# One block for three phases of a decoder layer, with work of the next phase placed inside the last steps of the one before

**Profiler page.** One profiled execution on the slowest core, in us unless ns is written; L12 is line 12 of the kernel. 1 busy time (PEld: TensorE's weight loads), 2 busy tenths in 40 slices (PEclk: granted clock), 3 DMA queues, 4 the chain that ended last, 5 costly groups with the idle time before them and its releaser, 6 DMA issues. The chain is left out here.

```text
span 1439.9 us, 20724 instructions
## 1 busy us (share of the span) xinstructions
PE 1343.1 (93%) x7056; PEld 881.1 (61%) x7056; DVE 956.8 (66%) x1806; ACT 807.9 (56%) x1062; POOL 621.9 (43%) x312
## 2 busy tenths in 40 slices
PE   6999768999999999999999999999999997699995
PEld 4777545566566656656665665666566563466663
DVE  6678736765666576566667646666764664599996
ACT  2334435665656566565656656565665654565653
POOL 3513003553545355354535535453553543343432
PEclk9999979999999999999999999999999999799998
DMA  5211220000100100010010001001000100111101
GB/s 175 96 58 47 72 91 1 1 1 1 61 1 1 60 0 0 0 60 0 0 60 0 0 0 60 0 0 60 0 0 0 45 1 15 31 43 44 44 15 44
DMA packets 25535, 42.85 MB, mean 30 GB/s; under 512 B 3441, under 2 KB 7937, under 8 KB 25489
## 3 DMA queue, kind: packets, MB, share of 16 engines
q1 hardware_dynamic: 24672, 39.10, 8.0%
q0 software_dynamic: 816, 3.15, 0.6%
HBM read 29.66 MB, written 12.58 MB: 29 GB/s over the span
## 5 line engine op out<-in xcount | busy, mean ns | idle before, releaser
L907 DVE CUSTOM_DVE_ANT_0 junk<-ps,mask 128x512 bf16<-128x512 f32 x512 | 319.7, 686 | 98.0 <-PE ps L1039 96.8
L729 POOL TENSOR_TENSOR acc<-prob 128x1024 f32<-128x1024 f32 x64 | 153.2, 2394 | 489.1 <-ACT prob L773 489.1
L773 ACT ACTIVATE prob<-ps,mcol 128x1024 f32<-128x1024 f32 x256 | 282.2, 1117 | 135.3 <-PE ps L1033 128.7
L732 POOL TENSOR_TENSOR acc<-acc,prob 128x1024 f32<-128x1024 f32 x128 | 303.9, 2374 | 11.5
L1054 PE MATMUL ps<-prob,v_b 128*64 128x512 f32 x1024 | 244.5, 598 | 0.0
L1054 PEld LDWEIGHTS ps<-prob,v_b 128*64 128x64 f32 x1024 | 67.7, 136 | 133.0 <-issue 109.5
L912 DVE TENSOR_TENSOR ps<-ps,recip 128x512 f32<-128x512 f32 x64 | 44.8, 699 | 155.0 <-ACT recip L788 155.0
L1253 POOL TENSOR_TENSOR relu<-relu 128x512 f32<-128x512 f32 x64 | 79.9, 1252 | 109.1 <-ACT relu L1294 108.9
L1031 PE MATMUL ps<-q_hi,k_hi 64*128 64x512 f32 x512 | 114.7, 443 | 4.1 <-ACT prob L773 1.6
L1039 PE MATMUL ps<-k_hi,q_hi 64*128 64x512 f32 x512 | 103.0, 397 | 4.5 <-DVE nmx L907 2.0
L786 ACT ACTIVATE recip<-ps 128x512 f32<-128x512 f32 x64 | 38.2, 598 | 115.4 <-PE ps L1062 115.4
(11 more groups left out here) (205 smaller groups left out, 2917.0 us busy)
## 6 DMA issues: line engine op xcount, KB each, us to landing
x_in<-in_xT SPq DMA_DIRECT2D x8, 512.0 KB, 3.6
x_scratch<-x_a SPq DMA_DIRECT2D x8, 512.0 KB, 2.8
raw<-x_scratch SPq DMA_DIRECT2D x8, 512.0 KB, 5.1
raw<-in_cT SPq DMA_DIRECT2D x8, 512.0 KB, 6.0
x_res<-x_scratch SPq DMA_DIRECT2D x8, 512.0 KB, 4.5
y_scratch<-y SPq DMA_DIRECT2D x8, 512.0 KB, 3.1
y_c<-y_scratch SPq DMA_DIRECT2D x8, 512.0 KB, 3.6
outT<-x SPq DMA_DIRECT2D x8, 512.0 KB, 2.7
```

The lines of the kernel that those rows point to most:

```text
L729: pool.tensor_tensor(total, prob[:, 0], prob[:, 1], ALU.add).then_inc(acc_out, 1)
L732: pool.tensor_tensor(total, total, prob[:, kt], ALU.add).then_inc(acc_out, 1)
L773: act.activation(prob[:, i].rearrange("p h t -> p (h t)"), SCORE[i % 2].rearrange("p h t -> p (h t)"), ACT.Exp, scale=SCALE, bias=mcol[:, ...
L907: dve.tensor_tensor_reduce(junk[:, t % 2, h], SMAX[t % 2][:, h], mask[:], -1.0, -LOWEST, ALU.add, ALU.min, nmx[:, t, h * DH:h * DH + 1]).t ...
```

**Starting point.**

- median of three runs: 1444.05 us (1442.32 to 1445.12)
- profiled execution, its own time: 1441.72 us
- its span in the trace: 1439.9 us
- granted TensorE clock, mean: 0.978
- busy: PE: 1343.1 us, 93%
- busy: PE weight loads: 881.1 us, 61%
- busy: DVE (VectorE): 956.8 us, 66%
- busy: ACT (ScalarE): 807.9 us, 56%
- busy: POOL (GpSimd): 621.9 us, 43%
- linear attention, cross attention, feed-forward: about 0 to 188, 191 to 1221, 1225 to 1440 us

**Reference program.**

```python
def linear_attention(x, W_q, W_k, W_v, W_g, W_o, log_decay):      # chunks of 32 tokens
    Q, K, V = x @ W_q.T, x @ W_k.T, x @ W_v.T
    decay = sigmoid(log_decay[0])
    mask = where(diff >= 0, decay ** diff, 0)                     # diff: row less column, 32 x 32
    S = einsum("bncd,bnkd->bnck", Qc, Kc) * mask
    O = einsum("bnck,bnkd->bncd", S, Vc).reshape(B, T, D)
    return sigmoid(x @ W_g.T) * O @ W_o.T + x

def cross_attention(q_in, k_in, v_in, key_mask, ...):             # 16 heads of 64
    qw, kw, vw = q_in @ Wq + bq, k_in @ Wk + bk, v_in @ Wv + bv
    a = softmax(where(key_mask, qw . kw / sqrt(64), -inf))
    return (a @ vw) @ Wo + bo

def feed_forward(x, ...):                                         # hidden 1024, ternary weights
    h = bitlinear(x, w_fc) + gate * (x @ v.T @ fast_b.T @ u.T)
    r = maximum(h, 0)
    return bitlinear(r * r, w_proj)

x = layernorm(x + linear_attention(x, ...))
x = layernorm(x + cross_attention(x, ctx, ctx, mask, ...))
x = layernorm(x + feed_forward(x, ...))
```

**Modification.** All phases now stand in one block, with one set of semaphores, so no engine waits for the others between phases. The end of linear attention is handed on as functions, and cross attention calls them in its own opening: TensorE makes the first two pairs' keys before the last batch's output projection, the queries after it, and puts the mean and variance matmuls between the first values. GpSimd rounds and splits the first batch's inputs and Wo (ScalarE and VectorE did), Wo has a tile of its own and is loaded at the start. Within the last batch of cross attention the feed-forward's weights are rounded and split and its first batch is loaded, normalised and split. The last pair's denominators, output projection and residual stand between the hidden tiles of the feed-forward's first batch. Banks of PSUM and the order of the tiles in SBUF are changed to allow this. The diff is cut to its core; shifts of indentation are not shown.

```diff
         ps = whole.enter_context(nc.psum_tensor("ps", [P, 8, T], F32))
+        block = whole.enter_context(nc.Block())
+        with ExitStack() as ctx:
+            f = FeedForward(ctx, sb, sem, c, ps)
         with ExitStack() as attention:
...
             c["raw"] = sb(attention, "raw", [P, 2, DK, T], F32)
+            c["wo"] = sb(attention, "wo", [P, PAIRS, D], F32)
...
-            c["bv"] = sb(attention, "bv", [P, PAIRS], F32)
             with ExitStack() as ctx:
+                la = linear_attention_phase(block, ctx, sb, sem, a, c, ps, x1_dram)
-                linear_attention_phase(nc, ctx, sb, a, c, ps, x1_dram)
             with ExitStack() as ctx:
+                ca = cross_attention_phase(block, ctx, sb, sem, a, c, ps, x1_dram, y2_dram, la, f)
+        ffn_phase(block, f, ca, c, sem, y2_dram, out)
...
+        sp.wait_ge(la.f_step, 3 * DK + DK)
+        load_masks(0)
+        la.store_last()
+        sp.wait_ge(la.qm_ps, 2 * B)
-            load(0)
-            sp.dma_start(wo, a["Wo"].rearrange("(k p) n -> p k n", p=P)).then_inc(wo_in, 16)
         load_residual(0)
+        sp.wait_ge(la.stored, 16 * B)
         next_load(1)
...
+        sp.wait_ge(x_split, B)
+        sp.wait_ge(c_split, B)
+        sp.wait_ge(stored, 32)
+        for b in range(2):
+            sp.dma_start(f.y2[:, b], batch_cols(y2_dram, b)).then_inc(f.y_in[b], 16)
-            sp.wait_ge(stored, 16 * (B - 2))
-            sp.dma_start(c["y2"][:, 0], batch_cols(y2_dram, 0)).then_inc(next_in, 16)
-            sp.wait_ge(next_in, 16)
         store(B - 1)
-            sp.wait_ge(stored, 16 * B)
...
+        def split_output_weight():
+            pool.wait_ge(wo_centred, 2)
+            pool.wait_ge(la.y_out, 2 * B)
+            pool.tensor_copy(wo_hi[:], wo[:]).then_inc(wo_split, 1)
+            pool.wait_ge(wo_split, 1)
+            pool.tensor_tensor(wo_lo[:], wo[:], f32(wo_hi[:]), ALU.subtract).then_inc(wo_split, 1)
...
+                if last and p == PAIRS - 2:
+                    pool.wait_ge(q_ps, PAIRS * B)
+                    f.ternary(pool)
         pool.memset(f32(nmx[:]), 0.0).then_inc(consts, 1)
         pool.memset(f32(ones_r[:]), 1.0).then_inc(consts, 1)
+        pool.wait_ge(la.raw_in, 32)
+        pool.tensor_copy(c_hi[:], raw_c).then_inc(c_rounded, 1)
+        split_c(0)
+        pool.tensor_copy(x_hi[:], raw_x).then_inc(x_rounded, 1)
+        split_x(0)
+        split_output_weight()
         batch(0, True, False)
...
+                if last and p == HALF - 2:
+                    f.norm2_square(act, 0, 0)
+                if last and p == PAIRS - 2:
+                    f.weights_hi(act)
-                        round_x(b + 1, False)
                 if not head:
                     reciprocal_estimate(g - 1, first and p == 1)
                 values_copied(g, p % 2, first and p < 2)
                 if nxt:
                     shift_row(g + 1)
+                if first and p == 1:
+                    act.wait_ge(la.stored, 16 * B)
                 if p > 0:
                     attended_hi(b, g - 1, p - 1, first)
                 elif not first:
                     attended_hi(b - 1, g - 1, PAIRS - 1, False)
+                if last and p == PAIRS - 2:
+                    f.norm2_root(act, 0, True)
                 if nxt2:
                     keys_hi(g + 2, p2)
                     if p == PAIRS - 3 and not last:
+                        round_c(b + 1)
-                            round_c(b + 1, False)
                     queries_hi(g + 2, p2)
                 if p == PAIRS - 1 and not last:
+                    act.wait_ge(pv_ps, PAIRS * (b + 1))
+                    values_out(b + 1, range(2 * NT))
-                        values_out(b + 1, False)
...
+        act.wait_ge(la.vec_in, 16 * 5)
+        act.wait_ge(la.f_step, 3 * DK + DK)
-            round_c(0, True)
-            round_x(0, True)
         for g in range(2):
+            keys_hi(g, g, FIRST_KEY[g])
+        for g in range(2):
+            queries_hi(g, g, FIRST_QUERY[g])
+        values_out(0, (0, 1, 2))
+        la.square_last()
+        values_out(0, (3, 4, 5))
+        la.deviation_last()
+        values_out(0, (6, 7))
-                keys_hi(g, g)
-                queries_hi(g, g)
-            values_out(0, True)
         shift_row(0)
-            act.wait_ge(wo_centred, 2)
-            act.activation(wo_hi[:], wo, ACT.Copy).then_inc(wo_split, 1)
-            act.wait_ge(wo_split, 2)
         batch(0, True, False)
         with act.Fori(1, B - 1) as b:
             batch(b, False, False)
         batch(B - 1, False, True)
+        def last_reciprocal():
             reciprocal_estimate(PAIRS * B - 1, False)
+        def last_attended():
             attended_hi(B - 1, PAIRS * B - 1, PAIRS - 1, False)
+        ca.last_reciprocal_estimate, ca.last_attended_hi = last_reciprocal, last_attended
...
+                if last and p == PAIRS - 2:
+                    f.weights_lo(dve, 0)
                 if not (first and p == 0):
                     reciprocal(g - 1)
                     normalise(g - 1, (p - 1) % PAIRS)
...
+                if last and p == HALF - 2:
+                    f.sum_squares2(dve, 0, True)
+                if last and p == PAIRS - 2:
+                    f.weights_lo(dve, 1)
+                    f.normalise2(dve, 0, 0)
+        dve.wait_ge(la.vec_in, 16 * 5)
+        for g in range(2):
+            keys_lo(g, g, FIRST_KEY[g])
+        la.finish_y_last()
+        la.normalise(B - 2)
+        for g in range(2):
+            queries_lo(g, g, FIRST_QUERY[g])
-            first_split()
         prepare_mask(0, True)
         prepare_mask_columns(0, True)
+        la.deviate_last()
+        dve.tensor_reduce(wo_sum[:], wo[:], AX.X, ALU.add).then_inc(wo_centred, 1)
+        la.normalise(B - 1)
-            for g in range(2):
-                keys_lo(g, g)
-                queries_lo(g, g)
-            dve.wait_ge(wo_in, 16)
-            dve.tensor_reduce(wo_sum[:], wo, AX.X, ALU.add).then_inc(wo_centred, 1)
         dve.wait_ge(wo_centred, 1)
+        dve.scalar_tensor_tensor(out=wo[:], in0=wo_sum[:].rearrange("p (k o) -> p k o", o=1).to_broadcast([P, PAIRS, D]),
+                                 scalar=-1.0 / D, in1=wo[:], op0=ALU.mult, op1=ALU.add).then_inc(wo_centred, 1)
-            dve.scalar_tensor_tensor(out=wo, in0=wo_sum[:].rearrange("p (k o) -> p k o", o=1).to_broadcast([P, PAIRS, D]),
-                                     scalar=-1.0 / D, in1=wo, op0=ALU.mult, op1=ALU.add).then_inc(wo_centred, 1)
         dve.wait_ge(bo_ps, 1)
+        dve.tensor_tensor(bo[:], c["bo"][:], ps[:, 1, 0:1].to_broadcast([P, DK]), ALU.subtract).then_inc(bo_centred, 1)
-            dve.tensor_tensor(bo[:], c["bo"][:], ps[:, 3, 0:1].to_broadcast([P, DK]), ALU.subtract).then_inc(bo_centred, 1)
         dve.wait_ge(bo_centred, 1)
         dve.wait_ge(consts, 2)
         negated_maxima(0, 0, 0)
-            dve.wait_ge(wo_split, 1)
-            dve.tensor_tensor(wo_lo[:], wo, f32(wo_hi[:]), ALU.subtract).then_inc(wo_split, 1)
         batch(0, True, False)
         dve.reg_mov(tiles_scored, NT * (per_pair(1, 0) + 1) + 1)
         with dve.Fori(1, B - 1) as b:
             batch(b, False, False)
         batch(B - 1, False, True)
+        def last_reciprocal():
             reciprocal(PAIRS * B - 1)
             normalise(PAIRS * B - 1, PAIRS - 1)
+        ca.last_reciprocal = last_reciprocal
+        ca.last_attended_lo = lambda: attended_lo(PAIRS * B - 1, PAIRS - 1)
+        ca.last_projected = lambda: projected_out(B - 1, 1, False)
-            attended_lo(PAIRS * B - 1, PAIRS - 1)
-            projected_out(B - 1, 1, False)
...
+                if last and p == PAIRS - 1:
+                    pe.wait_ge(f.rs2_out, 1)
                 key_scores(g, p, 1)
                 if nxt:
                     pe.wait_ge(q_lo_out, g + 2)
...
+                if last and p == PAIRS - 2:
+                    f.var2_first(pe)
                 if nxt:
                     maxima_to_row(g + 1)
                 if nxt2:
...
+        pe.wait_ge(la.stage_split, 2 * 2 * DK * 3)
+        pe.wait_ge(la.g_out, B)
+        for g in range(2):
+            keys(0, g, g, FIRST_KEY[g])
+        la.outputs_last()
+        pe.wait_ge(la.s_out, B)
         for g in range(2):
+            queries(0, g, g, FIRST_QUERY[g])
+        pe.wait_ge(la.vec_in, 16 * 5)
-                if g:
-                    pe.wait_ge(k_lo_out, g)
-                keys(0, g, g)
...
         for m in range(DK):
+            mm = pe.matmul(ps[:, 1, 0:1], c["mean_w"][:], c["bo"][:, m:m + 1], start=(m == 0), stop=(m == DK - 1))
-                mm = pe.matmul(ps[:, 3, 0:1], c["mean_w"][:], c["bo"][:, m:m + 1], start=(m == 0), stop=(m == DK - 1))
         mm.then_inc(bo_ps, 1)
+        pe.wait_ge(la.y_out, 2 * B)
+        values(0, (0, 1))
+        la.mean_last()
+        values(0, (2, 3, 4))
+        la.variance_last()
+        values(0, (5, 6, 7))
-            values(0)
```

(201 more changed lines are left out.)

2090 lines of the change are left out of this document (974 added, 1116 removed).

**Estimate beforehand.** TensorE was taken to bound the long middle but mostly wait at the two seams. Savings of 20 to 21 us and about 25 us make some 45: 1444 less 45 is 1399 us, range 1389 to 1412.

**Effect.** Change in run time: -2.9%.

The changed kernel takes 1402.32 us (median of four runs, 1400.76 to 1403.6) against 1444.31 us for the kernel before (1442.32 to 1445.12). The ratio is 0.9714, with a 95% interval of 0.9702 to 0.9726: 42.0 us less, where 45 were forecast and the range was 1389 to 1412.

A forecast was written before the change was run, and what follows sets the result against it.

The forecast's parts named there:

- First seam: From the last output projection of linear attention to the first key scores: 47.3 us becomes 27 us, saving 20 to 21 us.
- set the pace: VectorE paces the opening up to the first key scores: low parts, last residual, two normalisations, centring of Wo, then maxima.
- Second seam: From the last weighted values to the first hidden tile: the 31.2 us gap goes, saving about 25 us net.
- the last pairs: End of cross attention: ScalarE and VectorE work plus waiting for the first norm before a score tile cost 4 us together.
- the last pair's reciprocal, projection and residual inside the first feed-forward batch, 4 to 5 us: Tail work of cross attention moved into the feed-forward's first batch: claimed to cost 4 to 5 us there.
- the 1.5 us for the half clock given back: Feed-forward's start: the first hidden tile follows the weighted values directly at full clock, giving back 1.5 us more.
- The steady feed-forward: Rest of the feed-forward: keeps its pace, VectorE busy 97.6 of 100 us, so the gain is neither lost nor grown.
- The rival: In-order queues block each other at both seams, returning all 45 us and a few more: 1450 us; chance of slower 0.02.

**Why the prediction was right in its sum, and where its terms missed.**

**The main cause.** The kernel got 42.0 us faster because the two seams between the phases lost their idle time: 16.7 us because the engines no longer wait at a phase's end for each other and for the last store, and 14.0 us because the next phase's work is interleaved with the tail. With the work of TensorE, ScalarE and VectorE at both seams put back in turn in one block, the kernel took 1416.27 us against 1402.32 us. With a wait of these three engines for the last store added at both seams, it took 1432.96 us. Of the other 11 us to the kernel before, 4.9 come from nothing but the new order of the cross attention's tiles in SBUF (the kernel before with only that took 1439.12 us against 1443.97 us on the same chip). The last 6.2 us (1439.12 less 1432.96) are what is left. In the traces 3.8 of them lie at the two seams (1.6 and 2.2 us), where the merge also brought inputs and weights loaded earlier and the first batch split ahead on GpSimd. That these are the cause is not shown; they were not run one by one.

**What bounds the kernel at the change: right.** The prediction held that TensorE mostly waits at the seams, for the block to end, for splits, and for a norm that goes engine by engine, and that no arithmetic goes away. Of the 38.1 us between the two traces, TensorE's busy time fell by only 7.7 us, and its idle time by 30.4.

**First seam: right in size.** The prediction gave it 20 to 21 us, from the last batch's projection to the first key scores in 27 us. The traces have 19.4 us from the last batch's attention to the first key scores (55.7 to 36.3 us), and 27.7 us from the projection's end at 176.6 to the scores at 204.35. VectorE did set the pace as forecast: the last step of the centring of Wo (2.28 us) ended at 197.3, and only then did the maxima start, while TensorE waited 4.68 us for them. The prediction said less of why the gain is there. It put it to the new order; the runs give the new order 6.5 us (1408.82 us with this seam alone in turn; 8.3 us in the traces). The greater part is there with the seam in turn. There the wait for the last store is worth 9.4 us in the traces (53.8 us for the seam with it and 44.4 without).

**Second seam: the gap right, two terms wrong.** The 31.2 us between the last weighted values and the first hidden tile went completely (-0.1 us after), as forecast, and the last pairs cost 4.1 us (984.0 us for the 64 pairs, against 979.9 us in the kernel before with only the tiles reordered), where 4 were taken off. The term that failed is "the last pair's reciprocal, projection and residual inside the first feed-forward batch, 4 to 5 us": that batch grew by 11.8 us, from 21.9 to 33.7. The added work was counted too small: the projection and the denominators alone are some 6.4 us of TensorE's time at full clock. And the order of one in-order queue was not counted. TensorE has the projection ahead of hidden tiles 6 and 7, waits 3.87 us in it for the last low part, does most of the rest of it at the half clock, and keeps ScalarE without a tile for 10.76 us. With the projection behind those two tiles the batch took 27.5 us and the kernel 1394.68 us, 7.6 us less. The other term is the 1.5 us for the half clock given back. They did come back where they were put: the first nine matmuls of that batch took 4.0 us before and 2.2 after. But the half clock returned behind the new waits, in the last pair, after 2.67 us of waiting for the first norm, and in that projection, where it cost some 2.7 us. So the seam gave 15.4 us (31.3 less 4.1 and 11.8) and not about 25 (the terms stated add up to 23.7 to 24.7).

**What the prediction did not have.** The 4.9 us from the tiles' places made up for half of that miss. The sum came within 3 us, then, with the second seam 10 us too large and a gain of 5 us left out. That closeness is in part luck, and the two traces, which differ by 38.1 us and not 42.0, lie further from 45. The steady feed-forward kept its pace, as was said: seven batches in 179.9 us against 179.3, VectorE busy for 97.62 of 100 us in both.

**The other side.** The rival had the in-order queues block each other at both seams until the whole gain was gone. GpSimd was not late for the keys: the first of them followed the last batch's attention with no wait. ScalarE was held by a norm once: in the last pair three steps of the first norm kept the first exponentials some 1.3 us behind their scores (1176.25 to 1177.57 us). A blocking of this kind did happen at the second seam, in TensorE's queue: the early place of the projection cost 7.6 us, and in the last pair TensorE waited 2.67 us for the first norm, beside a gain of 42.0 us.

**What to carry to other kernels.**

Before work is interleaved across a phase boundary, ask what the boundary alone costs: here a meeting of the engines that waits for the last store was worth 16.7 us at two seams, more than the interleaving as first built (14.0 us). With the projection in its better place the interleaving was worth 21.6 us (1416.27 less 1394.68). Where tail work is put into an engine's in-order queue, place it behind the instructions that others wait for, and trace the chain of the last operand it needs: the projection two tiles later was worth 7.6 us. And when a rewrite also moves tiles, measure the layout by itself, since it can stand in for a gain that the rewrite did not bring: here the new order alone was worth 4.9 us.

**What the runs showed of the hardware.**

- The spacing of matmuls of 512 columns with split float32 operands, each with its own 128x128 weights, depended on where the operands lie in SBUF: 233 ns from one value matmul to the next in the kernel before, 227 ns with nothing changed but the tiles' places (384 matmuls). Most of the key and query matmuls (768) went from between 232 and 237 ns to between 227 and 231 ns, and those of the output projection from between 228 and 230 ns to between 226 and 227 ns. The whole kernel became 4.9 us shorter. Scores with operands of 64 partitions stayed at 232 to 233 ns. What about the addresses does it is open; no run separated a tile's own start from its neighbours.
- The Trainium skill, "TensorE: Matmul & The Clock Gate", section "Back-to-back issue gap", gives about 216 ns for an isolated matmul of 512 columns at 2.4 GHz, and about 131 ns a matmul for a sustained stream of weight loads and matmuls. The traces here have 227 and 233 ns for a stream in which every matmul has its own weight load. They do not bear out the 131 ns, and the measured spacing is the one to plan with.
- A wait of 2.67 us of TensorE in the last pair and one of 3.87 us in the first feed-forward batch were each followed by matmuls at 1.2 GHz (0.68 us a row, where it was 0.43 ahead of the wait, and 0.63, where it was 0.39), in stretches with a granted clock of 0.76 (1180 to 1185 us) and 0.53 (1205 to 1210 us). In the kernel with the projection behind two more hidden tiles the second wait was 1.15 us, and the full clock stayed (0.40 us a row behind it).
- The store of 512 KB at the end of linear attention took 2.8 us from issue to landing (median of eight). With the wait for it put back, the first keys came 7.93 us after the variance: some 4.8 us until the norm ahead of the store had ended, and 3.1 us until the store had landed.
